# Waits on TensorE's signals inside GpSimd's runs of scatters and gathers

**Profiler page.** One profiled execution on the slowest core, in us unless ns is written; L12 is line 12 of the kernel. 1 busy time (PEld: TensorE's weight loads), 2 busy tenths in 40 slices (PEclk: granted clock), 3 DMA queues, 4 the chain that ended last, 5 costly groups with the idle time before them and its releaser, 6 DMA issues. The chain is left out here.

```text
span 1067.9 us, 17684 instructions
## 1 busy us (share of the span) xinstructions
PE 713.7 (67%) x6542; PEld 569.7 (53%) x6587; DVE 548.7 (51%) x1652; ACT 313.1 (29%) x535; POOL 251.2 (24%) x258
## 2 busy tenths in 40 slices
PE   4957286777857766736043999999304374299995
PEld 2433274454445445524033999999203353299995
DVE  5986985996799593333311333333254486122221
ACT  1014234443551544312011444444003343111110
POOL 5002102111120210042573000001487404122222
PEclk9989698978979986578556999999656675599998
DMA  3981005223340854013744888887423203588860
GB/s 129 148 114 37 1 3 178 44 29 62 130 61 2 316 207 167 21 60 96 275 153 151 292 292 284 291 293 253 126 79 96 62 0 103 199 245 243 242 194 4
DMA packets 75561, 151.73 MB, mean 142 GB/s; under 512 B 12768, under 2 KB 36064, under 8 KB 72544
## 3 DMA queue, kind: packets, MB, share of 16 engines
q1 hardware_dynamic: 62064, 124.27, 37.4%
q0 software_dynamic: 10224, 21.12, 7.1%
q10 hardware_dynamic: 3200, 5.38, 1.4%
HBM read 91.01 MB, written 60.43 MB: 142 GB/s over the span
## 5 line engine op out<-in xcount | busy, mean ns | idle before, releaser
L1348 PE MATMUL scores<-wgu,zero 128*128 128x192 f32 x512 | 98.4, 337 | 2.2 <-issue 2.2
L1015 ACT ACTIVATE E<-scores 128x1280 f32<-128x1280 f32 x64 | 77.4, 1237 | 72.0 <-PE scores L416 32.8
L748 DVE TENSOR_REDUCE block_maxima<-scores 128x10 f32<-128x1280 f32 x64 | 92.4, 1486 | 8.1 <-PE scores L400 7.1
L1449 DVE TENSOR_TENSOR gated_up<-gated,scores 128x192 f32<-128x192 f32 x64 | 22.7, 355 | 129.7 <-ACT gated L1490 110.7
L1348 PEld LDWEIGHTS scores<-wgu,zero 128*128 128x128 f32 x512 | 86.1, 199 | 2.4 <-issue 2.4
L1770 PE MATMUL scores<-xgT,w 128*128 128x128 f32 x736 | 86.9, 277 | 0.0
L1770 PEld LDWEIGHTS scores<-xgT,w 128*128 128x128 f32 x736 | 85.2, 194 | 0.1
L1153 POOL TENSOR_SCALAR_AFFINE_SELECT E<-E 128x256 f32<-128x256 f32 x64 | 27.2, 449 | 208.4 <-ACT E L1015 208.3
L1365 PE MATMUL scores<-wd,gated_turned 96*128 96x256 f32 x256 | 68.9, 393 | 10.4 <-ACT gated_turned L1477 5.8
L1481 ACT COPY zero<-misc 128x512 f32<-128x512 f32 x64 | 37.5, 586 | 100.8 <-PE misc L1341 62.3
L1341 PE MATMUL misc<-cf,xg 128*128 128x128 f32 x256 | 40.6, 282 | 33.1 <-DMA xg<-expert_rows 30.9
(11 more groups left out here) (294 smaller groups left out, 1503.4 us busy)
## 6 DMA issues: line engine op xcount, KB each, us to landing
w<-in_w SPq DMA_DIRECT2D x23, 1024.0 KB, 4.9
expert_rows<-zero SPq DMA_DIRECT2D x32, 512.0 KB, 6.2
xg<-expert_rows SPq DMA_DIRECT2D x64, 256.0 KB
expert_outputs<-xnT SPq DMA_DIRECT2D x64, 256.0 KB
wgu<-in_wgu SPq DMA_DIRECT2D x32, 384.0 KB, 3.6
rows_by_expert<-zero SPq DMA_DIRECT2D x21, 408.0 KB, 5.8
wd<-in_wd SPq DMA_DIRECT2D x32, 192.0 KB, 3.8
w<-in_w ACTq DMA_DIRECT2D x8, 512.0 KB
```

The costliest lines, as they stand in the source:

```text
L748: nc.vector.tensor_reduce(bm[:, c, h, :], scores[:, slot, 0:WIDE].rearrange("p (a n) -> p a n", n=P), AX.X, ALU.max).then_inc(s_fd, 1)
L1015: nc.scalar.activation(to[:, h, :], scores[:, k % 2, 0:WIDE], ACT.Exp, scale=SCALE).then_inc(s_fa, 1)
L1348: ins = nc.tensor.matmul(scores[:, j % 2, t * 2 * F0:(t + 1) * 2 * F0], xgT[:, j % 2, k, t * P:(t + 1) * P], wgu[:, j // GE, j % GE, k, :] ...
```

**Starting point.**

| what | value |
|---|---|
| time, median of 3 (lowest to highest) | 1067.79 us (1067.23 to 1068.71) |
| the profiled execution: its time, its span | 1069.59 us, 1067.9 us |
| busy TensorE / VectorE / ScalarE / GpSimd | 67% / 51% / 29% / 24% |
| granted TensorE clock, mean | 0.82 |
| GpSimd, 32 scatters of the first half | 31.5 us busy, 985 ns each |
| GpSimd, 32 scatters of the second half | 31.1 us busy, 973 ns each |
| GpSimd, 16 + 48 gathers | 16.4 us, 1024 ns each + 54.6 us, 1139 ns each |
| DMA queues for instructions | 73 packets, 0.96 MB |

**Reference program.**

```python
# layer 0, mixture of experts: 64 experts, 8 per token, 256 slots per expert
scores, idx = top_k(softmax(x @ gate_w.T), 8)
xbuf = zeros((E, C, D)).at[e_sorted, pos].set(x[tok_sorted], mode='drop')      # scatter
g = einsum('ecd,efd->ecf', xbuf, w_gate); u = einsum('ecd,efd->ecf', xbuf, w_up)
y = einsum('ecf,edf->ecd', silu(g) * u, w_down)
out = out.at[tok_sorted].add(y[e_sorted, safe_pos] * (s_sorted * valid))       # gather
# layer 1, linear attention: phi = elu + 1, kv = cumsum(phi(k) * v), out = (phi(q) * kv * scale) @ Wo.T + bo
# layer 1, mixture of experts: 8 experts, 2 per token
```

**Patch.** GpSimd waits at further places for counters that TensorE raises: the transposes (`s_tr`, `s_t`, `s_th0`), the logits and ranks (`s_lg`, `s_rk`), gate-and-up and down of an expert (`s_gu`, `s_y0`), the projections and the output of the linear attention (`s_pr`, `s_oo`). No transfer, buffer or other instruction is changed.

```diff
@@ expert stage, GpSimd
                     for g in range(EARLY, HT * K0):
+                        if g == EARLY + 4:
+                            pool.wait_ge(s_tr, 12)
+                        if g == EARLY + 8:
+                            pool.wait_ge(s_lg, 2)
+                        if g == EARLY + 12:
+                            pool.wait_ge(s_rk, 2)
                         scatter(pool, g // HT, g % HT, xn0[:, g % HT, :])
                     pool.wait_ge(s_idx, 4)
                     for k in range(K0):
                         for t in range(HT):
+                            if t == 0 and k > 5:
+                                pool.wait_ge(s_y0, k - 5)
+                            if t == 1 and k > 1:
+                                pool.wait_ge(s_t, k - 1)
+                            if t == 2 and k > 4:
+                                pool.wait_ge(s_th0, k - 4)
+                            if t == 3 and k > 2:
+                                pool.wait_ge(s_gu, k - 2)
                             scatter(pool, k, HT + t, xn[:, t, :])
...
                         if g == NT:
                             pool.wait_ge(s_st[1], 16 * ((E0 - K0) // NY + 1))
+                        if g % 2:
+                            pool.wait_ge(s_gu, min(E0, E0 - 2 + g // 2))
+                        elif g:
+                            pool.wait_ge(s_y0, min(E0, E0 - 5 + g // 2))
                         rows = (E0 - K0 + 1 + k) * CAP
@@ linear attention, GpSimd
                         t, k = gather_at(g)
+                        q, r = divmod(g - NG, GQ)
                         pool.wait_ge(s_acc0, g - NG + 1)
+                        if r == 3 and q > 1:
+                            pool.wait_ge(s_oo, QT * (q - 1))
+                        if r == 4 and q:
+                            pool.wait_ge(s_tr, 12 + at_lin(q - 1) + 1)
+                        if r == 7 and q:
+                            pool.wait_ge(s_pr, 2 * q - 1)
+                        if r == 8 and q > 1:
+                            pool.wait_ge(s_tr, 12 + at_ffn(q - 2) + 1)
+                        if r == 10 and q:
+                            pool.wait_ge(s_pr, 2 * q)
```

**Forecast.** TensorE was taken to bound the 64 experts and sparse feed-forward, mostly waiting between them. Giving back 7, 13 and 4 us (24), less about 1 for added waits, 1067.8 - 23 made about 1045 us, between 1026 and 1062.

**Outcome.** Faster: a run takes 1.6% less time than it did.

The changed kernel takes 1051.03 us (median of 7 runs, 1048.05 to 1054.81), the kernel before 1068.97 us (8 runs, 1067.23 to 1072.54) beside it: 0.9835 of its time, 95% interval 0.9816 to 0.9855, so faster by 17.9 us. Beside other runs of the kernel before it took 1050.98 us against 1062.56 us, 0.9884 (0.9842 to 0.9927). The changed kernel's time hardly moved between the two comparisons; the kernel before ran at 1067 to 1073 us in the first and at 1055 to 1070 us in the second, and once at 1052 us. So the gain is 17.9 us in the one and some 12 us in the other. The ratios leave out slow runs, those more than 1.5% above the fastest of the same kernel; the medians keep them, so the two can differ.

A forecast was written before the change was run, and what follows sets the result against it.

The forecast's parts named there:

- the 23 forecast: Whole kernel: 24 us given back, of which the added waits take back about 1; 1067.8 - 23 is about 1045 us.
- Other engines are held while GpSimd's run goes on, and stopping it ends the hold-up: Expert and linear-attention stages: GpSimd's back-to-back indirect transfers hold up other engines; waits that stop it give back 24 us.
- Instruction supply as the likely reason: Gaps of 16.10, 9.80, 12.37 and 5.28 us during GpSimd's runs: engines held up, most likely by instruction supply.
- The linear stage gives back 13 us: Linear-attention stage: of two ownerless stretches, 9.80 + 12.37 us, 13 come back; gathers still need issue time, paced later.
- the forecast charged them about 1 us: All added waits: no transfer added, little cost when all goes well; together they take back about 1 us.
- The expert stage gives back 7 + 4 us: Expert stage: 7 of TensorE's 16.10 us idle after the third expert's gate-and-up, 4 of 5.28 us at the last down projection.
- The way to the other side: Hold-ups have another cause; three quarters each repay a gather's issue and landing (about 1.0 + 2.66 us): 1079 us; slower 0.10.

**Why the prediction was right, and where its terms were not.**

The main cause of the gain is the linear-attention stage, with 8 to 12 us of it. Before, GpSimd issued its gathers there without a break from 780.9 to 836.3 us, and two results of TensorE were taken by ScalarE 10.0 and 10.3 us after the matmuls' recorded ends. With GpSimd's run broken both were taken 0.03 us after it. With the waits of this stage alone the kernel took 1055.48 against 1065.22 us (0.9926 of its time, 0.9892 to 0.9961); with those of the expert stage alone 0.9967 (0.9928 to 1.0005), which is not clear of nothing. The forecast of 1045 us (1026 to 1062) was too low by 6 us. That 17.9 us came so near the 23 forecast is in part luck: beside other runs of the kernel before the same change brought 12 us (1050.98 against 1062.56 us).

*Other engines are held while GpSimd's run goes on, and stopping it ends the hold-up.* Right, and tested: six pauses of 2.3 us on a scratch tile, with no signal of any engine, took both held stretches away (1058.14 against 1065.22 us, 0.9950, 0.9921 to 0.9978). Waiting for ScalarE's and VectorE's signals instead of TensorE's took them away as well (1057.13 us). Halving the gathers' bytes left 22.0 us of held waits where there were 22.2 us, though three of its eight runs were some 10 us quicker than the rest, for a reason that no trace shows.

*Instruction supply as the likely reason.* Not borne out. Between 550 and 586 us, around the longest gap of the kernel before, the instruction queues moved nothing:

```profile
q1 hardware_dynamic: 1639, 3.13, 25.5%
q0 software_dynamic: 896, 2.43, 18.4%
```

These are all the queues with packets in that window (packets, MB, share of 16 engines). Nor did they move anything from 800 to 839 us, around the two held stretches of the linear stage. In the held stretches compared here, it was always a result of TensorE that an engine waited for, and the trace's record of TensorE's counter rises only at the end of the stretch: at 819.96 us, 0.03 us before ScalarE goes on. The recorded end of a matmul is modelled, so it may be the result or only its signal that was late. The Trainium skill, Perfetto Trace Analysis, section Tensor Engine Instruction (MATMUL, LD_WEIGHTS), says the same: the end is estimated, and the semaphore is raised once PSUM has acknowledged all bytes. In the longest gap TensorE had begun the third expert's matmuls at 558.60 us, and only at 576.8 to 577.0 us does the trace record four of its signals, within 0.2 us and in the order in which their matmuls had ended (554.99 to 561.50 us). That speaks for the signal, not the matmul; what holds it inside the chip stays open.

*The linear stage gives back 13 us.* Nearly right: 11.4 us in the two traces (17.4 less the 6.0 us with which the stage began), 9.7 us with these waits alone, and 11.6 us as the whole change against its expert-stage part. By the ratios it is 8 to 9 us in these two comparisons. In the traces it was 16.7 us at the second quarter (22.7 less 6.0), and 5 us were lost again: the third and fourth quarter's transposes are 20.6 us apart now and were 17.3 us apart before, when GpSimd's gathers were far ahead. In the changed kernel two gathers, at 2.7 us of landing each, stand in the chain of waits there; another 1.8 us went behind the fourth quarter's transposes. That the added waits cost all of this is read from the chain, not tested; the forecast charged them about 1 us.

*The expert stage gives back 7 + 4 us.* This is the step that failed in size. TensorE did gain: 6.6 us at the ninth expert, of which 4.3 us came from routing that ended earlier, and 19.1 us at the last down projection. But the stage does not end with TensorE. In the changed kernel, in the one with the expert-stage waits alone, and in the four others tried (the linear stage's waits alone, waits on ScalarE's and VectorE's signals, pauses, halved rows), the next stage began 5.9 us after the last of GpSimd's 16 gathers; only in the kernel before, where TensorE's end was held to 768.16 us, did it begin 8.2 us after. The added waits stretch those 16 gathers from 21.0 to 23.9 us. So of 19.1 us only 6.1 reached the next stage in the profiled pair, against the 11 forecast. And most of the 6.1 us is the one profile of the kernel before, in which the stage began at 772.63 us: in the three kernels that left the expert stage as it was (the linear stage's waits alone, the pauses, the halved rows) it began at 767.57 to 768.89 us, in the four profiles with waits in it at 765.65 to 767.69 us, 1.8 us earlier on average. The runs with the expert stage's waits alone agree: some 3.5 us, not clear of nothing (0.9967, 0.9928 to 1.0005).

*The way to the other side,* hold-ups with another cause and 3.7 us more per quarter, did not come. Its price, a gather's issue and landing again in each quarter, may be in the 5 us lost in the later quarters.

**What to carry to other kernels.**

Where an engine waits long for a matmul whose record ended long ago, look at what GpSimd was doing: if it issues indirect transfers back to back, try a break in the run. Here a short pause of its own was enough; waits for TensorE's progress in the same stage did better (1055.48 against 1058.14 us). Before counting a gain, find out which engine ends the stage: here TensorE came 19 us earlier and the next stage still waited for GpSimd's gathers.

**What the runs showed of the hardware.**

A result of TensorE can reach its consumer up to 22 us after its matmuls' recorded end while GpSimd issues indirect gathers or scatters of 128 rows every 1.3 us (in the kernel before, the second expert's gate-and-up ended at 554.99 us and ScalarE took it at 576.83). The signals that TensorE owes then come together, in that gap four within 0.2 us (576.8 to 577.0 us), while signals between ScalarE and VectorE in such a run came within 0.1 us. It is not a fixed delay. In the kernel before, the first quarter's transposes were taken at once (end 801.17, taken 801.21 us) after 20 us of unbroken gathers, the next two results 0.6 and 10 us late. A late one came 1 to 5 us after a break (523.57 to 526.70 us, 572.12 to 576.83, 764.41 to 765.65, 836.28 to 838.99), or now and then inside the run. Runs of the kernel before ranged from 1052 to 1073 us, those of the changed kernel from 1047 to 1055 us.

The first 12 scatters, which run under the attention and were left unbroken, still stand beside such a gap in the changed kernel, on TensorE, whose wait ends 0.6 us after the run does (470.70 + 0.97). Whether it has the same cause was not tried:

```profile
472.24 2.79 PE L512 MATMUL misc<-E,xnT 128*32 128x128 f32 x48 [7.46 <-remote]
```
